# A pre-norm attention and FP4 feed-forward block: the last two head pairs split by query tiles, one move in sixteen handed from SyncE to GpSimd, and all orders laid out anew

## The chip, the cores and the metric

The kernel runs on all 8 cores of one Trainium2 chip, with the same program on each and no traffic between them. Each core has two of the 16 batches of 512 tokens. The metric is the device time of the slowest core in microseconds; one figure stands for the median of several runs.

## The reference, cut to what matters

Everything is float32. `x` has 16 batches of 512 tokens with 128 features.

```python
n = layernorm(x)                                      # no scale, no shift
q, k, v = (einsum('bpd,hdk->bphk', n, W) + b ...)     # 16 heads of 64
s = einsum('bqhk,bKhk->bhqK', q, k) / 8               # causal: keys after the query are masked
z = einsum('bKhk,bhqK->bqhk', v, softmax(s))
x = x + einsum('bqhk,hkd->bqd', z, O) + Ob

n = layernorm(x)
gate, up = fp4_linear(n, w_gate), fp4_linear(n, w_up) # 128 -> 352
x = x + fp4_linear(silu(gate) * up, w_down)           # 352 -> 128
```

`fp4_linear` quantises both operands in blocks of 16 along the contracted dimension: each block is divided by its largest absolute value over 6, rounded to the grid 0, 0.5, 1, 1.5, 2, 3, 4, 6, and multiplied back.

## The kernel before, in words

**Tiling.** A core's 16 heads are taken as 8 pairs, two batches of them, so *pairs* 0 to 15. A batch has four query tiles of 128 tokens. For the feed-forward part a *duo* is two tiles (256 tokens): duos 0 and 1 belong to the first batch, 2 and 3 to the second. The causal mask means that query tile i meets i + 1 key tiles, and the rows of scores are kept in three *chunks*: chunk 0 is tile 3 alone (512 keys), chunk 1 is tile 2 with tile 0 (384 + 128), chunk 2 is tile 1 (256). A function's arguments are the pair, the chunk and the head of the pair (0 or 1).

**The course of one pair.** TensorE projects queries and keys (`project`, L275 to L277, three products each from a high and a low half) and, for eight pairs at a time, values (`vproj`). ScalarE copies them out (`queries`, `keys`, `take_v`). TensorE forms the scores (`scores`, L320); VectorE takes the row maxima while it copies them out of the bank (`row_max`, L819); ScalarE takes exponentials and row sums (`exp`, L627); VectorE inverts the sums (`invert`, L829); GpSimd scales the rows of chunks 0 and 1 (`normalise`, L548), ScalarE those of chunk 2 (L637). The probabilities must now be transposed. VectorE turns them in squares of 32 by 32 (`turn`, L842), and 16 DMAs of 80 KB put the squares in place in `pT` (`move_one`, L214): eleven are issued by SyncE (`moves`) and five by GpSimd (`move`), in float32. For the last pair, 15, TensorE transposes instead (`turn_on_pe`, L330) and ScalarE copies the result to `pT` (`take_turned`, L670), so this pair has neither turns on VectorE nor moves. Then TensorE multiplies values and probabilities (`values`, L350 and L355), ScalarE copies z out (`take_z`, L683), and TensorE adds the pair's share of the output projection to one bank that collects a batch (`oproj`, L447). After eight pairs VectorE adds that bank to the residual (`residual`, L882).

**The feed-forward part of a duo.** VectorE takes statistics, variance and, after a root on GpSimd (`f_root`, L540), the normalised tile (`f_norm`, L913). The quantising of it (`xq_max`, `xq_scale`, `xq_inv`, `xq_unit`, `xq_grid`, `xq_up`, `xq_down`, `xq_set`, and `xq_sign` for a scale) runs on VectorE with some steps on GpSimd. TensorE transposes (`xq_turn`, L395), ScalarE copies, TensorE forms gate and up (`gate_up`, L405 and L407), ScalarE takes a tanh, VectorE the product (`swiglu1`, `swiglu2`), and the same nine steps follow for it (`hq_...`, 704 columns instead of 256). Then `hq_turn` and `down` (L433) on TensorE, `output` (L1021) on VectorE and `store` on SyncE. `warm` and `warm_end` (L290, L296) are transposes whose results nobody reads.

**What sets the order.** Each engine has one list of these steps, written out by hand in its block, and runs it strictly in that order; a step begins with the waits for its semaphores. Seven banks go round in the order in which TensorE's steps take them (`take_bank`), and a step waits for the bank's last reader. SyncE's list is the moves of pair 0, of pair 1 and so on to 14, then the stores. The squares, `pT`, the score rows and z are held twice, for even and odd pairs: `wait_turned` (L216 to L222) lets the moves of pair h begin when its three chunks are turned and the value products of pair h - 2 are done, and `turn` waits for the moves of pair h - 2.

```python
    SYNC_MOVES, ACT_MOVES = 11, 0
    POOL_MOVES = 16 - SYNC_MOVES - ACT_MOVES
    PE_TURNED = (15,)
```

At the end of TensorE's list stand values(12), xq_turn(0), ffn_weights, oproj(12), scores(15, 0), the gate and up steps of duo 0, values(13), the six transposing steps of pair 15 with oproj(13) among them, values(14), values(15), oproj(14), oproj(15), and then only feed-forward steps and warm-up transposes. VectorE's residual(1) waits for oproj(15), and everything of duos 2 and 3 comes behind it.

Of the kernel before, what the change touches and what calls it, by code (L numbers as in the profile page):

```python
# [5 lines left out]
def preln_block_kernel(nc, x, wq, bq, wk, bk, wv, bv, wo, bo, w_gate, w_up, w_down, out):  # L6
# [9 lines left out]
    NB, SEQ, D = x.shape  # L16
# [20 lines left out]
    SYNC_MOVES, ACT_MOVES = 11, 0  # L37
    POOL_MOVES = 16 - SYNC_MOVES - ACT_MOVES

    PE_TURNED = (15,)  # L40
# [13 lines left out]
    with ctx:  # L54
# [101 lines left out]
        z_done, zt_taken, o_done = sem("z_done"), sem("zt_taken"), sem("o_done")  # L156
        res_biased, x1_done = sem("res_biased"), sem("x1_done")
# [36 lines left out]
        def turned_before(h):  # L194

            return len([n for n in range(h) if n not in PE_TURNED])

        def moved_before(h):

            return len([n for n in range(h % 2, h, 2) if n not in PE_TURNED])  # L200

        def wait_moved(eng, h):

            if h in PE_TURNED:
                return
# [4 lines left out]
        def move_one(eng, h, n, moved):  # L210

            d, c = divmod(n, 4)
            g = (c + d) % 4
            eng.dma_start(pT[32 * c:32 * c + 32, h % 2, g, :, :],  # L214
                          squares[h % 2][32 * g:32 * g + 32, c, :, :]).then_inc(moved, 16)

        def wait_turned(eng, h):

            for c in range(3):
                eng.wait_ge(p_turned[c], turned_before(h) + 1)  # L220
# [51 lines left out]
        def _(pe):  # L272
# [51 lines left out]
            def turn_on_pe(h, c, a):  # L324

                pe.wait_ge(p_normed[c], h + 1)
                n = PE_TURNED.index(h) + 1
# [6 lines left out]
            def values(pv):  # L334


                if pv in PE_TURNED:
                    for taken in p_banked_taken:
                        pe.wait_ge(taken, PE_TURNED.index(pv) + 1)
# [3 lines left out]
                wait_moved(pe, pv)  # L343
                halves = [(to[DH * a:DH * a + DH, :].rearrange("p (s g q) -> p s g q", g=4, q=32),
                           pT[:, pv % 2, :, 10 * a:10 * a + 10, :].rearrange("p g s q -> p s g q")) for a in range(2)]
                for j in range(NT):
                    wide = NT - max(j, 1)
                    for a, (z_rows, p_keys) in enumerate(halves):
                        v_keys = v1[:, pv // NPAIR % 2, j, 2 * (pv % NPAIR) + a, :]
                        last = nc.tensor.matmul(z_rows[:, 0:wide, :, :], v_keys, p_keys[:, j:j + 4 * wide - 3:4, :, :],  # L350
                                                start=(j == 0), stop=(j == NT - 1))
# [5 lines left out]
                last.then_inc(z_done, 1)  # L357

# [78 lines left out]
            def oproj(po):  # L437
# [8 lines left out]
                for j in range(NT):  # L446
# [3 lines left out]
                                            stop=(po % NPAIR == NPAIR - 1 and j == NT - 1))  # L450
# [4 lines left out]
            scores(1, 1); project(2, 1); vproj(2); vproj(3); scores(1, 2); vproj(4); vproj(5); scores(2, 1)  # L455
            scores(2, 0); vproj(6); vproj(7); project(3, 1); project(3, 0); scores(2, 2); project(4, 1); scores(3, 0)
# [676 lines left out]
```

## Time and profile before

| | |
|---|---|
| median of 3 runs | 186.83 us (186.68 to 205.27) |
| the profiled execution | 185.09 us, span 183.4 us on its slowest core, 180.7 to 183.4 us over the cores |
| granted TensorE clock | 1.000 on six cores, 0.991 and 0.990 on the two slowest |
| busy | TensorE 170.7 us (93%), VectorE 157.4 (86%), ScalarE 137.9 (75%), GpSimd 114.6 (62%) |
| moves | 165 on SyncE, 75 on GpSimd, 80 KB each |

The span runs from the first to the last instruction of a core; the time holds 1.7 us more. Busy counts the time in which an instruction ran on the engine. Instructions that only issue a DMA are listed for GpSimd as instructions of its own and for SyncE as those of its queue (SPq). Matmuls overlap: one starts before the one ahead has drained, so the length of one is more than its place in line.

### The profile page before, as it was taken

The numbers are of one execution on the slowest core, as the hardware profiler recorded it, in microseconds if no ns is written. First come the engines' busy times: TensorE is split into PE (matmuls) and PEld (weight loads), VectorE is DVE, ScalarE is ACT, GpSimd is POOL, SyncE is SP. The second block draws the span as 40 slices with busy tenths as digits, with TensorE's granted clock in tenths as the row PEclk, the third lists the DMA queues.
The fourth block names the chain that finished last, engine by engine and source line by source line (L and its number), as shares of the span: only waits on it lengthen the run. The fifth ranks groups of instructions, "written<-read, shape, count | busy, mean of one in ns | idle before, by whom it ended". The sixth has DMA issues, their size and how long they took to land.

```text
span 183.4 us, 4226 instructions; the slowest of 8 cores (180.7 to 183.4 us)
## 1 busy us (share of the span) xinstructions
PE 170.7 (93%) x1108; PEld 117.0 (64%) x1108; DVE 157.4 (86%) x498; ACT 137.9 (75%) x394; POOL 114.6 (62%) x206
## 2 busy tenths in 40 slices
PE   4889999999999999999999999999989899789973
PEld 4665566556656756657558556576737687668963
DVE  0595999999989989999998999989979619999980
ACT  2168999999999999999998999997885434031130
POOL 3202636785998987878869997897977444445000
PEclk9969999999999999999999999999999999999999
DMA  4868103675557766767676666775585200000102
GB/s 125 202 145 203 34 5 76 183 211 141 144 163 164 200 163 179 198 163 179 165 199 172 169 181 180 184 209 162 135 206 157 57 0 0 0 2 4 29 11 75
DMA packets 20920, 23.71 MB, mean 129 GB/s; under 512 B 10360, under 2 KB 14416, under 8 KB 20896
## 3 DMA queue, kind: packets, MB, share of 16 engines
q1 hardware_dynamic: 15616, 16.38, 34.3%
q0 software_dynamic: 2400, 6.15, 12.8%
q10 hardware_dynamic: 2880, 0.92, 2.1%
q8 instruction: 9, 0.15, 0.4%
q14 instruction: 15, 0.12, 0.2%
HBM read 3.24 MB, written 0.52 MB: 21 GB/s over the span
## 4 chain that ended last, share of the span: by engine, by line
SPq 42%; PE 29%; ACT 10%; issue 7%; DMA 5%; DVE 3%; POOL 1%; ACTq 0%; POOLq 0%; DVEq 0%
SPq L214 41%; ACT sc L627 5%; PE bank L320 4%; DMA w_in<-in_L_attn_Ks 4%; PE bank L350 3%; PE bank L433 3%; PE bank L275 3%; PE bank L296 3%; PE bank L276 2%; PE bank L277 2%; DMA pT<-w_in 2%; PE bank L405 2%; PE bank L447 2%; PE bank L407 1%; PE bank L330 1%
## 5 line engine op out<-in xcount | busy, mean ns | idle before, releaser
L627 ACT ACTIVATE sc<-sc,negmax 128x384 f32<-128x384 f32 (+3 forms) x128 | 70.5, 562 | 0.0
L819 DVE CUSTOM_DVE_ANT_0 sc<-bank,mask 128x512 f32<-128x512 f32 (+3 forms) x128 | 56.3, 479 | 3.2 <-PE bank L320 2.7
L548 POOL TENSOR_SCALAR sc<-sc,rinv 128x384 f32<-128x384 f32 (+1 forms) x96 | 51.0, 544 | 12.4 <-DVE rinv L829 11.7
L320 PE MATMUL bank<-k_sb,q_sb 64*128 64x384 f32 (+3 forms) x256 | 41.6, 451 | 0.1
L350 PE MATMUL bank<-pT,v 128*64 128x384 f32 (+2 forms) x256 | 37.2, 412 | 2.6 <-issue 1.4
L320 PEld LDWEIGHTS bank<-k_sb,q_sb 64*128 64x128 f32 x256 | 21.3, 186 | 14.5 <-issue 9.8
L350 PEld LDWEIGHTS bank<-pT,v 128*64 128x64 f32 x256 | 17.1, 136 | 14.8 <-issue 10.8
L627 ACT ACTIVATION_READ_ACCUMULATOR sc<-sc,negmax 128x1 f32 x128 | 25.8, 201 | 0.0
L842 DVE STREAM_TRANSPOSE squares<-sc 128x1024 f32<-128x1024 f32 (+1 forms) x24 | 24.1, 1042 | 0.9 <-DMA pT<-squares 0.5
L214 POOL DMA_DIRECT2D pT<-squares x40 | 20.6, 515 | 5.8 <-DVE squares L842 4.0
L842 DVE STREAM_TRANSPOSE w_in<-sc 128x1024 f32<-128x1024 f32 (+1 forms) x21 | 21.6, 1052 | 1.9 <-POOL sc L548 1.7
L214 POOL DMA_DIRECT2D pT<-w_in x35 | 18.1, 518 | 7.0 <-DVE w_in L842 5.8
L447 PEld LDWEIGHTS bank<-wo_sb,zT 128*128 128x128 f32 x128 | 15.6, 191 | 2.6 <-issue 1.3
L447 PE MATMUL bank<-wo_sb,zT 128*128 128x128 f32 x128 | 16.7, 279 | 0.0
L683 ACT ACTIVATE zT<-bank,bcol 128x512 f32<-128x512 f32 x16 | 11.0, 688 | 6.5 <-PE bank L350 6.5
L637 ACT ACTIVATE sc<-sc,rinv 128x256 f32<-128x256 f32 x32 | 14.5, 506 | 0.0
L649 ACT ACTIVATE q_sb<-bank,bcol 128x512 f32<-128x512 f32 x16 | 11.0, 685 | 0.4 <-PE bank L277 0.4
L661 ACT ACTIVATE k_sb<-bank,bcol 128x512 f32<-128x512 f32 x16 | 10.9, 684 | 0.4 <-PE bank L277 0.2
L819 DVE DVE_READ_ACCUMULATOR2_ANT negmax<- 128x1 f32 x128 | 10.5, 82 | 0.0
L535 POOL TENSOR_TENSOR xrstd<-xvar,half_pow 128x4 f32<-128x4 f32 x2 | 2.1, 1026 | 12.9 <-DVE xvar L861 12.9
L693 ACT ACTIVATE v<-bank 128x512 f32<-128x512 f32 x16 | 8.9, 593 | 1.0 <-PE bank L277 0.9
L725 ACT ACTIVATE hqT<-bank 128x512 f32<-128x512 f32 x4 | 2.4, 597 | 9.6 <-PE bank L416 9.6
(120 smaller groups left out, 290.5 us busy)
## 6 DMA issues: line engine op xcount, KB each, us to landing
pT<-squares SPq DMA_DIRECT2D x88, 80.0 KB, 2.5
pT<-w_in SPq DMA_DIRECT2D x77, 80.0 KB, 2.2
pT<-squares POOLq DMA_DIRECT2D x40, 80.0 KB, 2.6
pT<-w_in POOLq DMA_DIRECT2D x35, 80.0 KB, 2.5
w_in<-in_L_attn_Ks SPq DMA_DIRECT2D x2, 256.0 KB, 7.3
wo_sb<-in_L_attn_O SPq DMA_DIRECT2D x1, 512.0 KB, 6.2
out_x<-y_out SPq DMA_DIRECT2D x4, 128.0 KB, 1.9
w_in<-in_L_attn_Qs ACTq DMA_DIRECT2D x1, 256.0 KB, 5.2
```

The source lines that it names most:

```text
L214: eng.dma_start(pT[32 * c:32 * c + 32, h % 2, g, :, :], squares[h % 2][32 * g:32 * g + 32, c, :, :]).then_inc(moved, 16)
L320: last = nc.tensor.matmul(to[a][:, at:at + m], q_sb[rows, hs % 2, P * i:P * i + P], k_sb[rows, hs % 2, 0:m], start=True, stop=True)
L350: last = nc.tensor.matmul(z_rows[:, 0:wide, :, :], v_keys, p_keys[:, j:j + 4 * wide - 3:4, :, :], start=(j == 0), stop=(j == NT - 1))
L447: last = nc.tensor.matmul(acc[:, P * j:P * j + P], zT[:, po % 2, P * (NT - 1 - j):P * (NT - j)], wo_sb[:, po % NPAIR, :], start=(po % NPAI ...
L548: last = nc.gpsimd.tensor_scalar(p, p, rinv[:, h % 2, a, i:i + 1], 1.0, ALU.mult, ALU.mult)
L627: last = nc.scalar.activation(p, p, ACT.Exp, scale=-1.0, bias=negmax[:, he % 2, a, i:i + 1], accum_out=rsum[:, he % 2, a, i:i + 1])
L637: last = nc.scalar.activation(p, p, ACT.Copy, scale=rinv[:, h % 2, a, i:i + 1])
L649: nc.scalar.activation(q_sb[:, pj % 2, :], bank_at["q", pj][:, :], ACT.Identity, bias=bcol[:, r:r + 1]).then_inc(q_taken, 1)
L661: nc.scalar.activation(k_sb[:, pj % 2, :], bank_at["k", pj][:, :], ACT.Identity, bias=bcol[:, r:r + 1]).then_inc(k_taken, 1)
L683: nc.scalar.activation(zT[:, pv % 2, :], bank_at["z", pv][:, :], ACT.Identity, bias=bcol[:, r:r + 1]).then_inc(zt_taken, 1)
L819: last = nc.vector.tensor_tensor_reduce(out=sc[:, h % 2, a, AT[i]:AT[i] + m], in0=bank_at[f"S{c}{a}", h][:, at:at + m], in1=mask[:, SEQ - ...
L842: nc.vector.transpose(squares[ht % 2][:, :, :, :].rearrange("p c (a b) q -> p a b c q", a=2)[:, :, lo // P:hi // P, :, :], sc[:, ht % 2, : ...
```

## The change: what it does

**Moves.** SyncE issues ten moves of a pair and GpSimd six.

**Pairs 14 and 15** (`LATE`) are split by query tiles. Chunk 0 (query tile 3, the one with 512 keys) of both is transposed on TensorE; the other chunks of pair 14 are turned and moved as before, with moves that leave chunk 0 out, and the other chunks of pair 15 are transposed on TensorE as before. `values` for these pairs makes tiles 0 to 2, `oproj` projects tiles 0 to 2 and `residual(1)` waits for those. The copies, value products and projections of tile 3 follow in steps of their own: `values_late` and `oproj_late` on TensorE, `take_z_late` on ScalarE, and `residual_late` on VectorE, which adds the two pairs' share for tile 3 to the residual. Only the statistics of duo 3 wait for it.

**Orders.** All five lists are laid out anew from about pair 0's exponentials on; the steps ahead of them are as they were. GpSimd's `xq_unit(0)`, `xq_set(0)` and `xq_unit(1)` are now on VectorE, `xq_sign(1)` goes the other way, and GpSimd's `res_bias(1)` comes near the end of the attention part.

```diff
-    SYNC_MOVES, ACT_MOVES = 11, 0
+    SYNC_MOVES, ACT_MOVES = 10, 0
-    PE_TURNED = (15,)
+    LATE = (14, 15)
+    PE_TURNED = ((14, 15), (15,), (15,))
+    FULL, EARLY = slice(0, 10), slice(4, 10)
...
-            eng.dma_start(pT[32 * c:32 * c + 32, h % 2, g, :, :],
-                          squares[h % 2][32 * g:32 * g + 32, c, :, :]).then_inc(moved, 16)
+            to = pT[32 * c:32 * c + 32, h % 2, g, :, :]
+            of = squares[h % 2][32 * g:32 * g + 32, c, :, :]
+            if h in LATE:
+                to, of = (t.rearrange("p (a s) q -> p a s q", a=2)[:, :, EARLY, :] for t in (to, of))
+            eng.dma_start(to, of).then_inc(moved, 16)
...
+                one = int(pv in LATE)
-                for j in range(NT):
-                    wide = NT - max(j, 1)
+                for j in range(NT - one):
+                    wide = NT - max(j, 1) - one
...
+            def values_late(pv):
+                n = LATE.index(pv) + 1
+                for a in range(2):
+                    pe.wait_ge(p_banked_taken[a], PE_TURNED[0].index(pv) + 1)
+                to = take_bank("zl", pv, zlt_taken, n)
+                for j in range(NT):
+                    for a in range(2):
+                        v_keys = v1[:, pv // NPAIR % 2, j, 2 * (pv % NPAIR) + a, :]
+                        last = nc.tensor.matmul(to[DH * a:DH * a + DH, 0:P].rearrange("p (g q) -> p g q", q=32), v_keys,
+                                                pT[:, pv % 2, :, 10 * a + j, :], start=(j == 0), stop=(j == NT - 1))
+                last.then_inc(zl_done, 1)
...
-                for j in range(NT):
+                for j in range(NT - (po in LATE)):
                     last = nc.tensor.matmul(acc[:, P * j:P * j + P], zT[:, po % 2, P * (NT - 1 - j):P * (NT - j)],
...
+            def oproj_late(po):
+                pe.wait_ge(zlt_taken, LATE.index(po) + 1)
+                if po == LATE[0]:
+                    take_bank("ol", 0, xl_done, 1)
+                nc.tensor.matmul(bank_at["ol", 0][:, 0:P], zT[:, po % 2, 0:P], wo_sb[:, po % NPAIR, :],
+                                 start=(po == LATE[0]), stop=(po == LATE[-1])).then_inc(ol_done, 1)
...
+            def take_z_late(pv):
+                act.wait_ge(zl_done, LATE.index(pv) + 1)
+                act.wait_ge(o_done, pv - 1)
+                r = 2 * NPAIR + pv % NPAIR
+                nc.scalar.activation(zT[:, pv % 2, 0:P], bank_at["zl", pv][:, 0:P], ACT.Identity,
+                                     bias=bcol[:, r:r + 1]).then_inc(zlt_taken, 1)
...
+            def residual_late():
+                dve.wait_ge(ol_done, len(LATE))
+                dve.wait_ge(x1_done, NB)
+                nc.vector.tensor_tensor(x1[:, NB - 1, NT - 1, :], bank_at["ol", 0][:, 0:P], x1[:, NB - 1, NT - 1, :],
+                                        ALU.add).then_inc(xl_done, 1)
             def f_stats1(fs):
+                if fs == DUOS - 1:
+                    dve.wait_ge(xl_done, 1)
```

The new lists end so. TensorE, from values(10):

```python
            values(10); scores(14, 2); scores(14, 1); oproj(9); oproj(10); values(11); scores(15, 1); ffn_weights()
            oproj(11); scores(15, 2); scores(14, 0); scores(15, 0); xq_turn(0); values(12); gate_up(0, 0)
            gate_up(0, 1); turn_on_pe(15, 1, 0); turn_on_pe(15, 1, 1); values(13); oproj(12); oproj(13)
            turn_on_pe(15, 2, 0); turn_on_pe(15, 2, 1); turn_on_pe(14, 0, 1); values(14); values(15); oproj(14)
            oproj(15); turn_on_pe(14, 0, 0); turn_on_pe(15, 0, 1); turn_on_pe(15, 0, 0); values_late(14)
            values_late(15); xq_turn(1); oproj_late(14); oproj_late(15); hq_turn(0); gate_up(1, 0); gate_up(1, 1)
```

VectorE, around the residual of the second batch:

```python
            hq_max(0); hq_scale(0); hq_inv(0); hq_grid(0); hq_up(0); xq_down(1); hq_down(0); residual(1); f_stats1(2)
            f_stats2(2); f_var(2); f_norm(2); xq_max(2); xq_scale(2); xq_inv(2); residual_late(); f_stats1(3)
            xq_grid(2); f_stats2(3); xq_up(2); f_var(3); xq_down(2); swiglu1(1, 0); swiglu2(1, 0); f_norm(3)
```

GpSimd, from pair 13's moves:

```python
            move(13, 5); move(13, 2); move(13, 1); move(13, 4); normalise(14, 1); normalise(15, 1); move(14, 4)
            move(14, 2); move(14, 1); move(14, 5); move(14, 3); move(14, 0); xq_sign(1); normalise(14, 0); res_bias(1)
            hq_sign(0); normalise(15, 0); hq_unit(0); hq_set(0); f_root(2); xq_set(1); xq_sign(2); xq_unit(2)
```

Behind residual(1) VectorE has the same feed-forward steps as before, in another order and with residual_late. TensorE has 12 and 5 + 5 warm-up transposes placed elsewhere, the last ten behind the last product.

## Rows read from the trace of the kernel before

**Rows 1.** Stages: length, busy us of PE, PEld, DVE, ACT, POOL; clock, DMA, GB/s.

```profile
30.00:126.00 96.00, 96.00 (x637) 61.10 (x637) 91.74 (x304) 93.71 (x279) 78.70 (x147) 1.00 0.67 176
126.00:151.00 25.00, 22.35 (x174) 16.30 (x171) 17.68 (x51) 16.33 (x50) 17.34 (x29) 1.00 0.45 119
151.00:177.30 26.30, 23.76 (x167) 19.86 (x164) 25.58 (x65) 6.53 (x15) 8.54 (x11) 1.00 0.02 6
```

**Rows 2.** The page's chain of waits, shares of the span.

```profile
SPq 42%; PE 29%; ACT 10%; issue 7%; DMA 5%; DVE 3%; POOL 1%; ACTq 0%; POOLq 0%; DVEq 0%
```

**Rows 3.** SyncE's issues in order of time: start, length, what.

```profile
126.97 8.52 SPq L214 DMA_DIRECT2D pT<-w_in  x11
135.67 7.16 SPq L214 DMA_DIRECT2D pT<-squares  x11
```

**Rows 4.** TensorE's waits, 120 to 152 us: total, times, longest.

```profile
PE bank L350 <- issue: 1.4, 2, 0.8
PE bank L350 <- DMA pT<-w_in: 1.3, 1, 1.3
```

**Rows 5.** VectorE in order of time: start, length, line, operation, count, idle before.

```profile
150.94 0.69 DVE L882 TENSOR_TENSOR x_in<-bank,x_in 128x512 f32<-128x512 f32 x1 [4.07 <-PE bank L447]
...
153.98 0.60 DVE L913 TENSOR_SCALAR fn<-x_in,fmv,frstd 128x128 f32<-128x128 f32 x2
...
155.06 0.17 DVE L932 TENSOR_SCALAR xq_rec<-xq_max 128x16 f32<-128x16 f32 x1
...
176.41 0.89 DVE L261 TENSOR_TENSOR hq<-hq_y,hq_scale 128x704 f32<-128x704 f32 x1
...
180.63 0.42 DVE L1021 TENSOR_TENSOR y_out<-bank,x_in 128x256 f32<-128x256 f32 x1 [2.61 <-PE bank L433]
```

**Rows 6.** TensorE in order of time, end of the attention part.

```profile
134.75 0.76 PE L407 MATMUL bank<-wuT,xqT 128*128 128x352 f32 x2
...
142.51 1.04 PE L330 MATMUL bank<-ident,sc 128*128 128x128 f32 x8
144.38 0.87 PE L350 MATMUL bank<-pT,v 128*64 128x384 f32 x4 [0.83 <-issue]
...
148.85 2.05 PE L447 MATMUL bank<-wo_sb,zT 128*128 128x128 f32 x16
```

**Rows 7.** TensorE in order of time, the last turn.

```profile
177.39 0.62 PE L416 MATMUL bank<-ident,hq 128*128 128x128 f32 x4
```

**Rows 8.** The page's DMA issues: count, KB, median us from issue to landing.

```profile
pT<-squares SPq DMA_DIRECT2D x88, 80.0 KB, 2.5
```

**Rows 9.** The line of the moves: ns, least, median and most, by issuing engine.

```profile
L214 SPq DMA_DIRECT2D pT<-w_in x77: 507/591/2187, 36.1 to 134.9; - x77
L214 POOL DMA_DIRECT2D pT<-squares x40: 496/496/751, 29.3 to 136.5; - x40
```

**Rows 10.** Busy us, 50 to 130: all instructions, then the moves' line alone.

```profile
50.00:130.00 80.00, 79.44 (x545) 50.99 (x543) 76.02 (x261) 77.81 (x234) 67.77 (x124) 1.00 0.68 178
...
50.00:130.00 80.00, 27.90 (x55) 1.00 0.68 178
```

**Rows 11.** GpSimd's waits, 50 to 130 us.

```profile
POOL pT L214 <- DVE w_in L842: 4.4, 4, 1.6
POOL sc L548 <- DVE rinv L829: 3.0, 7, 0.7
POOL pT L214 <- DVE squares L842: 2.5, 3, 1.4
```

**Rows 12.** VectorE and GpSimd in order of time, around 138.6 us.

```profile
138.56 1.70 DVE L932 TENSOR_SCALAR xq_rec<-xq_max 128x16 f32<-128x16 f32 x1
...
137.06 3.17 POOL L548 TENSOR_SCALAR sc<-sc,rinv 128x384 f32<-128x384 f32 x6
```

**Rows 13.** ScalarE in order of time, a copy of z.

```profile
148.96 0.69 ACT L683 ACTIVATE zT<-bank,bcol 128x512 f32<-128x512 f32 x1 [1.47 <-PE bank L350]
```

**Rows 14.** GpSimd in order of time, the roots of duos 2 and 3.

```profile
152.96 1.39 POOL L540 TENSOR_TENSOR frstd<-fvar,half_pow 128x2 f32<-128x2 f32 x2 [4.05 <-DVE fvar L905]
```

More of the change, by code:

```diff
@@ L192, in preln_block_kernel, with turned_before @@
         wm, wsc, wrec = (t[:, :, :].rearrange("p a n -> p (a n)")[:, 0:WBLK] for t in (hm, hs, hr))
-        def turned_before(h):
-            return len([n for n in range(h) if n not in PE_TURNED])
+        def turned_before(h, c):
+            return len([n for n in range(h) if n not in PE_TURNED[c]])
         def moved_before(h):
-            return len([n for n in range(h % 2, h, 2) if n not in PE_TURNED])
+            return len([n for n in range(h % 2, h, 2) if n not in PE_TURNED[1]])
         def wait_moved(eng, h):
-            if h in PE_TURNED:
-                return
             eng.wait_ge(p_moved[h % 2], 16 * (SYNC_MOVES + ACT_MOVES) * (moved_before(h) + 1))
@@ L334, in values @@
             def values(pv):
-                if pv in PE_TURNED:
-                    for taken in p_banked_taken:
-                        pe.wait_ge(taken, PE_TURNED.index(pv) + 1)
+                for c, on_pe in enumerate(PE_TURNED):
+                    if pv in on_pe and not (pv in LATE and c == 0):
+                        for a in range(2):
+                            pe.wait_ge(p_banked_taken[2 * c + a], on_pe.index(pv) + 1)
                 if pv % NPAIR == 0:
@@ L1100, in _ @@
-            hq_grid(3); hq_sign(3); hq_up(3); hq_down(3); hq_set(3); output(1); output(2); output(3)
+            row_max(1, 0, 0); turn(0, 1); invert(0, 0); x_low(1); row_max(1, 2, 1); row_max(1, 2, 0); row_max(1, 1, 0)
+            invert(0, 2); row_max(1, 1, 1); keep_low(0, 1); turn(0, 2); turn(0, 0); invert(1, 2); invert(1, 0)
+            row_max(2, 0, 0); row_max(2, 1, 0); row_max(2, 0, 1); turn(1, 2); row_max(2, 1, 1); invert(1, 1)
+            row_max(2, 2, 1); row_max(2, 2, 0); turn(1, 0); turn(1, 1); row_max(3, 2, 0); row_max(3, 0, 0)
@@ new lines, in _ @@
+            turn(9, 2); row_max(11, 0, 1); invert(10, 0); row_max(11, 0, 0); row_max(11, 1, 0); invert(10, 2)
+            row_max(11, 1, 1); turn(10, 1); turn(10, 0); row_max(11, 2, 0); row_max(11, 2, 1); row_max(12, 0, 0)
+            invert(11, 1); row_max(12, 0, 1); turn(10, 2); residual(0); row_max(12, 2, 0); row_max(12, 2, 1)
+            f_stats1(0); f_stats1(1); f_stats2(0); invert(11, 2); row_max(12, 1, 0); f_stats2(1); row_max(12, 1, 1)
+            invert(11, 0); f_var(0); f_var(1); turn(11, 2); turn(11, 1); turn(11, 0); f_norm(0); row_max(13, 2, 0)
@@ new lines, in _ @@
+            xq_up(0); xq_down(0); xq_set(0); row_max(15, 2, 0); invert(14, 2); row_max(15, 2, 1); row_max(14, 0, 0)
+            invert(15, 1); turn(14, 2); turn(14, 1); row_max(14, 0, 1); row_max(15, 0, 0); row_max(15, 0, 1)
+            xq_unit(1); xq_grid(1); xq_up(1); invert(14, 0); invert(15, 2); swiglu1(0, 0); swiglu1(0, 1)
+            swiglu2(0, 0); invert(15, 0); swiglu2(0, 1); hq_max(0); hq_scale(0); hq_inv(0); hq_grid(0); hq_up(0)
+            xq_down(1); hq_down(0); residual(1); f_stats1(2); f_stats2(2); f_var(2); f_norm(2); xq_max(2); xq_scale(2)
```

225 lines of the change are left out of this document (110 added, 115 removed).

## The prediction

> **What bounds the kernel now.** I read the stages first. From 30 to 126 us TensorE is busy for 96.00 of 96.00 us, while VectorE has 91.74 and ScalarE 93.71 [rows 1]: every instruction of the attention part queues behind TensorE, at a granted clock of 1.00. From 126 to 151 us TensorE has 2.65 us free, VectorE 7.3, GpSimd 7.7. From 151 to 177.3 us VectorE is busy for 25.58 of 26.30 us: this last stretch belongs to the feed-forward part of the last three duos.
>
> The chain of waits then seems to contradict this, as it puts 42% of the span on SyncE's DMA issues [rows 2]. SyncE issues eleven moves a pair, at 7.16/11 = 0.65 us each for pair 14, and that list starts at 135.67, right behind the one of pair 13, which took 8.52 us [rows 3]. So SyncE's queue, too, is full up to pair 14. The waits of TensorE say what it costs: 2.7 us, all ahead of the value products (L350), where they wait for moved probabilities [rows 4]. One of the two that are put down to "issue" (0.83 us ahead of 144.38) ends 1.5 us after SyncE's last issue for pair 14 (135.67 + 7.16), so it is a landing as well. Thus TensorE's work bounds the stretch to 126 us, and SyncE costs at most those 2.7 us.
>
> The last stretch starts when the residual sum runs at 150.94 [rows 5], 0.04 us after the last output projection (148.85 + 2.05) [rows 6], and VectorE had been idle for 4.07 us before it. From there VectorE has no gap worth naming until 177.30 (176.41 + 0.89), when it finishes the last quantised tile; what follows is the turn on TensorE (177.39), the down product, the output at 180.63 and the store, which ends at 183.40, 6.10 us later [rows 5, 7].
>
> I call the start of that residual T0 = 150.94. The end is T0 + 26.36 of VectorE + 6.10.
>
> **What the change does to T0.** Work leaves the part ahead of T0 on TensorE:
> - The eight turns of pair 15's longest rows (1.04 us with their drain, some 0.87 where other products follow) go behind T0; four of pair 14's eight new turns come in ahead of it, half of that: -0.87 + 0.44 = -0.43.
> - The value products of pairs 14 and 15 take 148.85 - 144.38 = 4.47 us [rows 6]. 512 of 1280 columns go behind T0: -1.79.
> - The two output projections take 2.05 us; one of four tiles each goes: -0.51.
>
> Together -2.73 us. Scores, exponentials and maxima of those rows stay ahead of T0, only later in their orders.
>
> With ten moves SyncE needs 6.5 instead of 7.16 us a pair, some 9.8 us less over fifteen pairs, so it falls behind TensorE's work no more until its last list. There a wait stays: SyncE may start pair 14 only after the value products of pair 12, and needs ten issues (6.5) and a landing of 2.5 [rows 8], 9.0 us. In the new order TensorE meanwhile has four gate and up products (0.76 each with its drain, some 2.5 in line [rows 6]), 16 turns (1.75), the value products of pair 13 (half of 4.47, so 2.2) and two projections (2.05): 8.5 us. So 0.5 of the 2.65 us stays and 2.15 is recovered. The bounds are 0 and 2.65; I take a value near the upper end because the queue that causes the waits is the one relieved.
>
> That gives T0 - 4.9 us if nothing new is late.
>
> **GpSimd pays for SyncE.** It takes 15 more moves at 496 ns [rows 9]. From 50 to 130 us it is busy for 67.77 of 80 us, 27.90 of these in 55 moves [rows 10]. Eleven more cost 5.5 us; three quantising steps of the first duos go to VectorE, two of them in this stretch. So of 12.2 us not busy about 7 are left, the spaces between instructions included. It waited 9.9 us for VectorE there [rows 11]; a queue that is later waits less, so most of the added 5 us eats waiting. The cost to TensorE lies between 0 (all of it eats waiting) and 5 us (each microsecond reaches the normalised rows, the turns and the moves behind them). Nearest to the rows is the lower end, as the 9.9 us of waits exceed the load; with waits that can't be shifted I take 0.8 us.
>
> **VectorE, ScalarE.** VectorE loses one turn of pair 14 ahead of T0 (about 1 us) and gets three quantising steps of 128x256 from GpSimd, at 0.42 (the output's row has this size) 1.3 us. One such danger shows: a tensor_scalar on VectorE took 1.70 us from 138.56, where the next duo's took 0.17 [rows 5], and ended with GpSimd's row scaling at 140.2 [rows 12]. If all three new steps stood like that, 4.6 us would be added; VectorE's 7.3 us free between 126 and 151 us hold it, and I cost it at nothing. Without that cover up to 4.6 us would come ahead of T0. ScalarE gets two more copies of turned rows and, in place of two full copies of z, two pairs of shorter ones; a full copy is 0.69 [rows 13], so less than 2.8 us. Between 126 and 151 us it has 8.7 us free [rows 1]. Nothing. SyncE's moves of pair 14 carry fewer bytes in more pieces: nothing, as its queue has room.
>
> The new orders between 30 and 126 us I cost at nothing: TensorE had no idle time to give back there, and the same products have to run.
>
> **Behind T0.** TensorE first has 12 turns (1.3), the late value products (1.8) and the late projection (0.5); with the last copy of z between them the late sum is ready about 3.9 us after T0. VectorE needs the residual, statistics, variance, GpSimd's root, normalisation, maximum and inverse of the first duo before it asks for that sum: about 1.5 us from the residual to the variance of one duo (2.0 for two, as the root starts at 152.96), 0.8 for the root, and 1.45 from normalisation (153.98) over the scale (155.06 + 0.17) to the inverse, 3.75 us [rows 5, 14]. So the late sum arrives about when it is asked for. Two things are new on VectorE's path. It now runs the variance of one duo and then has nothing until the root: half of 1.39 [rows 14] plus a hand-over, 0.8 us; before, two products of another duo covered it. And the late residual, 128x128: above 0 and below 0.42, I take 0.25. Sum +1.05 us, and no other step changes number in this stretch. The moved warm-up turns on TensorE cost nothing: VectorE's work covers them, and the ten behind the last product lie beside output and store. If that cover were gone, ten turns would cost 1.1 us.
>
> **Sum.** -2.73 - 2.15 + 0.8 + 1.05 = -3.0 us. The profiled execution had 183.40 us of span in 185.09 us; it would become 180.4 in 182.1. The median of the runs before is 186.83, 1.74 above the profiled one, so the forecast there is 183.8.
>
> **Rivals.**
> 1. *GpSimd becomes the bound.* Its in-order queue holds the row scaling of a pair behind six moves; where these wait for VectorE's turns, scaling and with it the next turns are late. For it: GpSimd was 85% busy from 50 to 130 us and comes to 91% (73.3 of 80) if nothing else left its queue. Against it: 9.9 us of waiting to fill. It decides from where the added 5 us no longer fit into waits; then TensorE, which has no slack to 126 us, loses them: -4.88 + 5 + 1.05 = +1.2 us, 188.0, and 190.5 if VectorE, at 91.74 of 96 us, loses half as much again behind the late scaling. The Trainium skill (SBUF — State Buffer, section "SBUF: two separate sides") says that a DMA issued from GpSimd can't have its descriptors written while VectorE holds the port pair which the two share; by that rule this rival would be dearer. The moves on GpSimd show 751 ns at most against a median of 496 [rows 9], so the trace bears out little of it.
> 2. *The whole gain.* Nothing of GpSimd's load reaches TensorE, all 2.65 us come back: -2.73 - 2.65 + 1.05 = -4.3, 182.5. For it: SyncE, the cause of the only waits, is relieved. Against it: the list of pair 14 still takes 9.0 us.
> 3. *SyncE's relief is idle and the late part is late.* The waits of 2.65 us stay in other places, and the late sum comes 1.5 us after it is asked for: -2.73 + 0.8 + 1.05 + 1.5 = +0.6, 187.4. For it: by my count the late sum has no slack.
> 4. *The change does less than it says,* as the pair order stays bound by long issues on SyncE (up to 2187 ns [rows 9]): about -1.0, 185.8.
>
> **Chances.** Forecast (183 to 185.5) 0.44, whole gain 0.22, rival 3 0.12, rival 4 0.06, GpSimd 0.16. A measurement can tell about 2%, 3.7 us. Faster by more: rival 2 on its better side and the forecast's edge, 0.25. Slower by more (above 190.5) needs the dear form of rival 1 or several lists out of step, 0.15. Within: 0.60. The range runs from 181.6, past the whole gain, to 189.2, inside the dear form of rival 1.
>
> **What would show it.** T0 (the residual) 4 us earlier against the span's start; SyncE with gaps between its lists; TensorE without waits before value products except ahead of pair 14's; VectorE idle about 0.8 us ahead of the first normalisation behind T0 and not ahead of the late residual; T0 to the end 33.5 instead of 32.46 us. I am wrong if TensorE shows gaps between 30 and 126 us, if GpSimd's waits vanish while VectorE waits for its scaling, or if VectorE stands behind T0.

## The result, and the profile after

The changed kernel takes 185.39 us in the median of 15 runs (183.58 to 203.07), against 187.21 us of the kernel before on the same chip: a ratio of 0.9895, 95% interval 0.9854 to 0.9936, about 2.0 us less. Six more runs of it later gave 0.9894 [0.9853, 0.9935]. The comparisons leave disturbed runs out; as the first profile of the changed kernel is one of these, the rows below come from a later one of the same kernel, 184.97 us with a span of 183.2 us on its slowest core, core 4.

By the slowest cores alone these two profiled executions (185.09 and 184.97 us) would show no change. The spans of one run differ by 4 us, as two cores of this one show:

```profile
core 3: 179.2 us, clock 1.000
core 4: 183.2 us, clock 0.991
```

The cores start their first projection at different times, 10.3 us (core 3) and 11.7 us (core 4) behind the start of the span, and on some the granted clock is lower at first. In the page of core 4, in tenths over 40 slices of 4.6 us, that shows in the third and fourth slice and nowhere later:

```profile
PEclk9987999999999999999999999999999999999999
```

So I cut each core's span in three: the *head* from its first projection to its first value product, the *body* from there to T0, and the *tail* from T0 to the end. Means over the eight cores of each profile, with the time within the body in which TensorE did nothing, up to 25 us ahead of T0 (mid) and in those 25 us (late):

| kernel | head | body | tail | body + tail | idle mid | idle late |
|---|---|---|---|---|---|---|
| before | 28.36 | 110.82 | 32.46 | 143.28 | 0.09 | 2.14 |
| changed | 28.50 | 107.34 | 34.39 | 141.73 | 0.85 | 0.65 |

The body is 3.5 us shorter, the tail 1.9 us longer; 1.6 us remain, inside the measured interval (1.2 to 2.7 us). Two other profiles of the changed kernel give 107.34 for the body too, with tails of 34.35 and 34.36. Between the cores of one profile the body varies by 1.5 us (after) and 2.1 us (before), the tail by 0.1. The head varies most: from 27.35 us to 28.92 in the changed kernel's profile, where every core with a mean clock of 0.991 has about 28.9, and from 27.83 to 29.34 in that of before.

**The stages after**, with the columns of [rows 1], cut at this core's T0 of 148.83:

```profile
30.00:126.00 96.00, 94.93 (x636) 62.36 (x634) 91.73 (x310) 94.31 (x285) 84.55 (x156) 1.00 0.64 172
126.00:148.83 22.83, 21.35 (x165) 15.42 (x164) 18.19 (x51) 16.04 (x46) 19.29 (x34) 1.00 0.46 125
148.83:177.10 28.27, 26.60 (x208) 22.63 (x207) 26.07 (x67) 8.70 (x20) 9.28 (x12) 1.00 0.02 6
```

TensorE, which had no idle time from 30 to 126 us, now has 1.07 us, and GpSimd is busy for 84.55 instead of 78.70 us. The page's chain of waits, which had 42% on SyncE's queue [rows 2], no longer has that queue in it:

```profile
PE 39%; POOL 7%; issue 7%; ACT 5%; DVE 4%; POOLq 0%; ACTq 0%; DVEq 0%
```

By itself this shows little. The shares add up to 62%, as this chain is followed back only to 67 us, and in the kernel before the chains of cores 4 to 7 have at most 0.3% on SyncE's queue, though TensorE waits for moves there too. The lists and the waits say more.

SyncE's lists in order of time (start, length) have spaces of 0.39 and 0.43 us between the first three, where they stood back to back in [rows 3] (0.18 us); the last two still begin right behind the list ahead of them (0.17 and 0.11 us):

```profile
106.79 6.32 SPq L219 DMA_DIRECT2D pT<-squares  x10
113.50 7.45 SPq L219 DMA_DIRECT2D pT<-w_in  x10
121.38 6.37 SPq L219 DMA_DIRECT2D pT<-squares  x10
127.92 8.49 SPq L219 DMA_DIRECT2D pT<-w_in  x10
136.52 6.42 SPq L219 DMA_DIRECT2D pT<-squares  x10
```

TensorE's waits from 30 to 150 us (total, times, longest):

```profile
PE bank L359 <- issue: 1.4, 2, 0.9
PE bank L280 <- ACT zT L717: 0.4, 1, 0.4
PE bank L325 <- ACT k_sb L694: 0.2, 1, 0.2
PE bank L359 <- DMA pT<-w_in: 0.2, 1, 0.2
```

The first row is what is left of [rows 4]; the last, at 47.8 us, is there on three cores. The other two are new and recur on all eight cores: a projection waits for a bank until ScalarE has copied z out of it, and scores wait for ScalarE's copy of the keys. TensorE does not wait for GpSimd there, which I come back to.

**Behind T0**, VectorE in order of time, to be held against [rows 5]:

```profile
148.83 0.69 DVE L925 TENSOR_TENSOR x_in<-bank,x_in 128x512 f32<-128x512 f32 x1 [1.46 <-PE bank L470]
...
151.36 0.90 DVE L965 TENSOR_SCALAR fn<-x_in,fmv,frstd 128x128 f32<-128x128 f32 x2 [0.84 <-POOL frstd L572]
...
153.13 0.23 DVE L932 TENSOR_TENSOR x_in<-bank,x_in 128x128 f32<-128x128 f32 x1
...
172.47 0.88 DVE L266 TENSOR_TENSOR hq<-hq_y,hq_scale 128x704 f32<-128x704 f32 x1
...
175.32 0.89 DVE L266 TENSOR_TENSOR hq<-hq_y,hq_scale 128x704 f32<-128x704 f32 x1
...
180.09 0.42 DVE L1073 TENSOR_TENSOR y_out<-bank,x_in 128x256 f32<-128x256 f32 x1 [2.59 <-PE bank L456]
```

and TensorE:

```profile
152.25 0.71 PE L481 MATMUL bank<-wo_sb,zT 128*128 128x128 f32 x4
...
171.02 3.00 PE L301 MATMUL bank<-ident 128*128 128x128 f32 x26
173.86 0.60 PE L439 MATMUL bank<-ident,hq 128*128 128x128 f32 x4
...
176.88 0.60 PE L439 MATMUL bank<-ident,hq 128*128 128x128 f32 x4
```

VectorE idles 0.84 us for the root, and not ahead of the late residual at 153.13, whose sum TensorE finished at 152.96. The tail's 1.9 us come from three places. From T0 to the last quantised tile (175.32 + 0.89) are 27.38 us, 1.02 more than before. The last turn then starts at 176.88, 0.67 us behind that tile, where it was 0.09 before [rows 5, 7]: +0.58. And from the start of the last output to the end are 3.11 us (183.20 - 180.09), where it was 2.77: +0.34, of which the steps between the last turn and that output give 0.03 back.

### The profile page after: what moved, and what is told of

It reads as the page before. It is cut to its first block, busy times and chain, and to the rows that moved or that the text cites. A ratio compares the mean times of both kernels' runs of the same rounds, so it can differ in the third digit from the quotient of the medians.

```text
span 184.7 us, 4373 instructions; the slowest of 8 cores (178.7 to 184.7 us)
## 1 busy us (share of the span) xinstructions
PE 173.0 (94%) x1140; PEld 121.9 (66%) x1140; DVE 156.7 (85%) x500; ACT 139.2 (75%) x398; POOL 121.1 (66%) x219
## 4 chain that ended last, share of the span: by engine, by line
PE 38%; POOL 7%; issue 6%; ACT 5%; DVE 4%; POOLq 0%; ACTq 0%; DVEq 0%
PE bank L325 8%; PE bank L359 8%; PE bank L301 5%; PE bank L470 4%; PE bank L456 3%; ACT sc L660 3%; PE bank L428 2%; PE bank L280 2%; PE bank L430 2%; POOL sc L580 1%; POOL pT L219 1%; PE bank L281 1%; PE bank L282 1%; POOL hq_y L618 1%; PE bank L365 1%
## 5 line engine op out<-in xcount | busy, mean ns | idle before, releaser
L660 ACT ACTIVATE sc<-sc,negmax 128x512 f32<-128x512 f32 (+3 forms) x128 | 70.6, 569 | 0.0
L862 DVE CUSTOM_DVE_ANT_0 sc<-bank,mask 128x384 f32<-128x384 f32 (+3 forms) x128 | 55.9, 477 | 1.9 <-PE bank L325 1.8
L325 PE MATMUL bank<-k_sb,q_sb 64*128 64x256 f32 (+3 forms) x256 | 40.9, 450 | 0.5 <-ACT k_sb L694 0.2
L359 PE MATMUL bank<-pT,v 128*64 128x384 f32 (+2 forms) x248 | 35.5, 406 | 1.3 <-issue 1.3
L325 PEld LDWEIGHTS bank<-k_sb,q_sb 64*128 64x128 f32 x256 | 22.7, 188 | 15.4 <-issue 10.7
L219 POOL DMA_DIRECT2D pT<-squares x48 | 24.8, 518 | 8.1 <-DVE squares L885 5.3
L885 DVE STREAM_TRANSPOSE squares<-sc 128x1024 f32<-128x1024 f32 (+1 forms) x23 | 23.2, 1038 | 1.2 <-POOL sc L580 1.2
L219 POOL DMA_DIRECT2D pT<-w_in x42 | 21.3, 508 | 2.9 <-DVE w_in L885 1.8
L717 ACT ACTIVATE zT<-bank,bcol 128x512 f32<-128x512 f32 (+1 forms) x16 | 10.8, 677 | 4.3 <-PE bank L359 4.3
L301 PE MATMUL bank<-ident 128*128 128x128 f32 x83 | 9.9, 273 | 0.0
```

The lines of the kernel that those rows point to most:

```text
L219: eng.dma_start(to, of).then_inc(moved, 16)
L301: nc.tensor.transpose(acc[:, 0:P], ident[:, :], ident[:, :])
L325: last = nc.tensor.matmul(to[a][:, at:at + m], q_sb[rows, hs % 2, P * i:P * i + P], k_sb[rows, hs % 2, 0:m], start=True, stop=True)
L359: last = nc.tensor.matmul(z_rows[:, one:one + wide, :, :], v_keys, p_keys[:, at:at + 4 * wide - 3:4, :, :], start=(j == 0), stop=(j == NT ...
L660: last = nc.scalar.activation(p, p, ACT.Exp, scale=-1.0, bias=negmax[:, he % 2, a, i:i + 1], accum_out=rsum[:, he % 2, a, i:i + 1])
L717: nc.scalar.activation(zT[:, pv % 2, at:SEQ], bank_at["z", pv][:, at:SEQ], ACT.Identity, bias=bcol[:, r:r + 1]).then_inc(zt_taken, 1)
```

## The experiments

Each row is a mean over the eight cores of one profile, in us. In two of these runs, the split alone and the changed kernel with eleven moves, cores 4 to 7 had a granted clock of 0.97 to 0.98 also from 50 to 130 us; so the body and TensorE's idle time in it are given for cores 0 to 3, which had 1.00 there in every run.

| run | body | tail | body, idle mid and late, cores 0 to 3 | ratio to before, or the one time |
|---|---|---|---|---|
| before | 110.82 | 32.46 | 111.34, 0.17, 2.56 | |
| changed | 107.34 | 34.39 | 107.32, 0.81, 0.64 | 0.9895 [0.9854, 0.9936] |
| split alone | 108.41 | 34.22 | 108.45, 0.12, 2.67 | 1.0046 [1.0005, 1.0087] |
| ten moves alone | 112.84 | 32.75 | 112.80, 2.49, 1.71 | 1.0145 [1.0082, 1.0208] |
| changed, eleven moves | 110.25 | 34.03 | 109.82, 1.51, 2.95 | 1.0044 [1.0008, 1.0080] |
| fewer warm-ups | 107.70 | 33.95 | | 184.04 us |
| no trailing warm-ups | 107.68 | 34.35 | | 186.06 us |
| GpSimd swap | 107.45 | 34.11 | | 185.99 us |
| filled root wait | 107.49 | 34.12 | | 185.21 us |
| three edits together | 107.45 | 33.62 | | 0.9873 [0.9820, 0.9925] |
| the same, padded | 107.38 | 33.32 | | 0.9837 [0.9744, 0.9931] |

**The body: which part of the change is worth what.** The first run has the two pairs split, with eleven moves and, up to residual(1), the lists of before without turn(14, 0); TensorE's continues as shown.

```diff
-    SYNC_MOVES, ACT_MOVES = 10, 0
+    SYNC_MOVES, ACT_MOVES = 11, 0
...
+ values(14); values(15); oproj(14); oproj(15); turn_on_pe(14, 0, 1); turn_on_pe(14, 0, 0)
+ turn_on_pe(15, 0, 1); turn_on_pe(15, 0, 0); values_late(14); values_late(15)
```

> The old orders with eleven moves on SyncE up to the residual of the second batch, but with the split of pairs 14 and 15, and the changed kernel's order behind it. Theory: the split alone takes 2.5 to 2.7 us off the body (about 108.2 on average, from 110.8) and brings the whole tail of 34.35; time 0.7 us less than before, 0.996 of it. Rival: the gain of the body comes from the relief of SyncE and the orders; body stays at 110 to 111 and the time is 1 to 2 us above before (1.005 to 1.01).

On cores 0 to 3 the body fell by 2.89 us, and TensorE's idle time stayed (0.12 and 2.67): what left the body is work, and the waits for SyncE are all still there. The tail rose by 1.76 us. Body and tail together are 0.65 us shorter over all cores, yet the measured time was no better than before: this profile's heads are 0.84 us longer, and five of its eight cores have a mean clock of 0.981 or 0.982. Over the runs compared the mean span of a core is 183.8 us against 183.6 of the kernel before on that chip, at mean clocks of 0.988 and 0.990; what takes the 0.65 us back is not shown.

The second takes the ten moves alone; GpSimd's sixth stands right behind its fifth of each pair, as here for pair 0.

```diff
-    SYNC_MOVES, ACT_MOVES = 11, 0
+    SYNC_MOVES, ACT_MOVES = 10, 0
...
+ move(0, 5)
```

> The old kernel and orders, but ten moves a pair on SyncE, and the sixth on GpSimd right behind the other five. Theory of the prediction: the waits ahead of value products at the end of the attention part fall from 2.2 us (mean over the cores) to about 0.7, body 109.3, tail 32.45, time 0.992 of before. Rival: GpSimd is the next to be late, its load of 5 us reaches TensorE, body 111 to 115 and time 1.00 to 1.02.

It is slower, by 1.45%. The waits of its slowest core from 50 to 130 us (total, times, longest):

```profile
DVE w_in L842 <- POOL sc L548: 2.7, 4, 1.2
PE bank L350 <- DMA pT<-w_in: 2.6, 2, 1.7
...
DVE w_in L842 <- DMA pT<-w_in: 1.8, 1, 1.8
...
POOL sc L548 <- DVE rinv L829: 0.5, 2, 0.3
```

GpSimd no longer waits for VectorE's inverses (3.0 us in [rows 11], 0.5 here); VectorE waits for GpSimd's scaling and for moves instead, and TensorE's idle time before the last 25 us grows from 0.17 to 2.49 us. The moves that TensorE waits for are GpSimd's: SyncE's lists have spaces of 1.4 and 2.1 us among them between 110 and 140 us (core 0), and on core 3 each of TensorE's three long waits ends 0.13 us after one of GpSimd's moves, the last of its pair to land. This is the mechanism of rival 1 of the prediction, in the old orders.

The third is the changed kernel with eleven moves on SyncE; GpSimd's sixth goes from all fifteen pairs, as here from pair 13.

```diff
-    SYNC_MOVES, ACT_MOVES = 10, 0
+    SYNC_MOVES, ACT_MOVES = 11, 0
...
-            move(13, 5); move(13, 2); move(13, 1); move(13, 4); normalise(14, 1)
+            move(13, 2); move(13, 1); move(13, 4); normalise(14, 1)
```

> The changed kernel with eleven moves on SyncE and five on GpSimd. Theory: the relief of SyncE is worth 0.7 to 1.5 us of the body: 108 to 108.8 in place of 107.3, and the waits stand ahead of the value products of pairs 13 and 14; time 0.995 of before. Rival: with the new orders the sixth move makes no difference, body 107.3, time 0.99. If the new orders lean on it, body 109.5 or more and no gain is left.

SyncE is full again, list behind list:

```profile
113.23 7.97 SPq L219 DMA_DIRECT2D pT<-w_in  x11
121.36 6.86 SPq L219 DMA_DIRECT2D pT<-squares  x11
128.38 7.89 SPq L219 DMA_DIRECT2D pT<-w_in  x11
136.39 7.41 SPq L219 DMA_DIRECT2D pT<-squares  x11
```

and TensorE's late idle time is 2.95 us instead of 0.64. Of its waits before that, the 0.2 to 0.4 us ahead of a projection at about 70 us are here as in the changed kernel, so they come from the new orders; the 0.23 us ahead of scores at about 87 us are not, so they go with the ten moves; and some 1.0 us ahead of the value products at 124.8 us are here alone.

By cores 0 to 3, then: the split takes 2.9 us out of the body. On it the new orders alone lose 1.4 (108.45 to 109.82), and the relief of SyncE in the new orders wins 2.5 (109.82 to 107.32), where in the old orders it lost 1.5. Those two only work together. New orders means all five lists and the three quantising steps that went to VectorE; which of these matters was not tried apart, nor were the old lists laid out for ten moves or the new ones for eleven. These three runs are from another chip than the profiles of before and of the changed kernel, but that is not the difference: the changed kernel without its trailing warm-ups, from that chip too, has a body of 107.54 us on cores 0 to 3.

**The tail: 26 warm-ups in the way.** The last turns but one, those of duo 2, wait in TensorE's list behind 26 transposes that nobody reads. In the list before, these 26 stood ahead of the turn of duo 1; now that turn and `down(1)` come first, so more warm-ups have a new place than the 12 and 5 + 5 named with the change.

```diff
- down(1); warm_end(26); hq_turn(2); down(2); hq_turn(3); down(3)
+ down(1); warm_end(20); hq_turn(2); down(2); hq_turn(3); down(3)
```

> Six of the 26 warm-up transposes ahead of the turn of duo 2's last tile are left out. Theory: these transposes hold that turn (0.5 us late) and through it the last turn; tail falls from 34.35 to about 33.85 us. Rival: VectorE's last quantised tile alone sets the end; tail stays within 0.1 of 34.35. Should the clock fall for want of them, tail grows.

The tail fell by 0.40 us, from the 34.35 of the changed kernel's two other profiles, against which these single edits are held. With 26 the turn of duo 2 starts at 173.86, 0.51 us after its tile is done (172.47 + 0.88); with twenty it starts 0.06 us after (TensorE, then VectorE, of the run's slowest core):

```profile
170.56 2.35 PE L301 MATMUL bank<-ident 128*128 128x128 f32 x20
172.95 0.66 PE L439 MATMUL bank<-ident,hq 128*128 128x128 f32 x4
```

```profile
172.01 0.88 DVE L266 TENSOR_TENSOR hq<-hq_y,hq_scale 128x704 f32<-128x704 f32 x1
```

The granted clock stayed at 1.00 there. Between the last two turns lie 3.0 to 3.1 us in every profile, for turn, copy, down product and next turn, so a late turn of duo 2 makes the last one late. Even with twenty the last turn starts 0.26 us behind its tile: VectorE's last two tiles now end 2.86 us apart, less than those 3.0, where it was 3.21 before.

**The trailing ten.**

```diff
- hq_turn(3); down(3); warm_end(5); warm_end(5)
+ hq_turn(3); down(3)
```

> The changed kernel without the ten transposes behind its last product. If they hold up the end, the 0.3 us by which the last output stands further from the end than before (3.09 against 2.77 us) go, and tail is 34.05; if it is the store, tail stays at 34.35.

The tail stayed at 34.35 us. The ten transposes behind the last product cost nothing, as predicted, and are not the cause of the 0.3 us behind the last output.

**The first normalisation.** It took 0.90 us for two instructions, 0.60 before [rows 5], while GpSimd ran `xq_set(1)` from 151.31 to 151.92.

```diff
- hq_set(0); f_root(2); xq_set(1); xq_sign(2)
+ hq_set(0); xq_set(1); f_root(2); xq_sign(2)
```

> On GpSimd the last quantising step of duo 1 goes ahead of the root of duo 2 and no longer runs beside the first normalisation on VectorE. Theory of a port held by GpSimd: the first two normalisations take 0.60 us again in place of 0.90, tail 34.35 - 0.3 = 34.05. Rival: they are slow because they follow the root at once; they stay at 0.90 and tail at 34.35.

With nothing on GpSimd beside it, it takes its 0.60 again, though it still follows the root at once, and the tail is 0.24 us shorter:

```profile
152.66 0.60 DVE L965 TENSOR_SCALAR fn<-x_in,fmv,frstd 128x128 f32<-128x128 f32 x2 [0.84 <-POOL frstd L572]
```

The Trainium skill (SBUF — State Buffer, section "SBUF: two separate sides") calls the port pair that VectorE and GpSimd share an exclusive lock, held for a whole instruction by whichever starts first. The trace agrees with it: the first of the two instructions took 0.65 us in place of 0.35 and ended 0.09 us behind GpSimd's.

**The wait for the root.** The residual is cut in two halves, so that VectorE has something to do while GpSimd takes the root.

```diff
- residual(1); f_stats1(2); f_stats2(2); f_var(2); f_norm(2)
+ residual_a(); f_stats1(2); f_stats2(2); f_var(2); residual_b(); f_stats1a(3); f_norm(2)
...
- residual_late(); f_stats1(3)
+ residual_late(); f_stats1b(3)
```

> The residual of the second batch is split: tiles 0 and 1 first, then statistics and variance of duo 2, then tiles 2 and 3 and the first statistic of duo 3 while GpSimd takes the root. Theory that VectorE's idle gap of 0.84 us behind the variance is on the path: about 0.5 us of the gap and of the work is hidden, tail about 33.85. Rival: another wait takes its place (the late residual or GpSimd's scaling step), tail stays at 34.2 to 34.4.

The wait fell from 0.84 to 0.18 us, but the tail by only 0.23, as VectorE is busy for 0.32 us more from T0 to the last quantised tile: the halves cost 0.42 us each where the whole took 0.69, and duo 3's two statistics taken apart 0.29 each where the pair took 0.49.

**Three edits together, and the changed kernel beside them.** The edits are those of the fewer warm-ups, the swap and the filled wait.

> The changed kernel with three edits of the end at once: twenty warm-up transposes in place of 26 ahead of the turn of duo 2, GpSimd's xq_set(1) ahead of the root of duo 2, and the residual of the second batch in two halves with a statistic between variance and normalisation. Theory (the three costs lie one behind the other on the way from the residual to the end): from the residual to the end 34.35 - 0.40 - 0.24 - 0.23 = 33.5 us, from the first value product to the residual 107.3 to 107.7 as in the changed kernel; time 0.8 us under the changed kernel's beside it, ratio to the kernel before about 0.985. Rival (they overlap, as VectorE or the warm-ups hold the end whichever is later): 33.9 to 34.1 us, and 0.3 us under the changed kernel.

> The changed kernel again, as the partner of the run with three edits of the end. Both theories: from the residual to the end 34.3 to 34.4 us as a mean over the cores, from the first value product to the residual 107.3 us, ratio to the kernel before 0.985 to 0.994.

The tail is 33.62 us, 0.73 less than those 34.35; the sum of the three was 0.87. They lie one behind the other, as the theory had it: on five cores the tail is 33.51 or 33.52 us, within 0.04 of the sum, though the late residual, which had been asked for just behind its sum, is now early there and waits for TensorE (core 3):

```profile
151.30 0.60 DVE L990 TENSOR_SCALAR fn<-x_in,fmv,frstd 128x128 f32<-128x128 f32 x2 [0.18 <-POOL frstd L572]
...
153.19 0.29 DVE L955 TENSOR_TENSOR x_in<-bank,x_in 128x128 f32<-128x128 f32 x1 [0.34 <-PE bank L481]
```

The 0.14 us lost in the mean come mostly from cores 1 and 5 (33.81 and 33.96 us). There the residual starts as early as GpSimd's `hq_set(0)`, on the others 0.5 to 1.1 us later; so GpSimd takes the root without a break behind the `xq_set(1)` that the swap put ahead of it, and VectorE waits 0.62 us for it instead of 0.18.

The median is 184.56 us (three runs, 184.28 to 184.68) against 185.06 us (five) of the changed kernel; the two ratios' intervals overlap. An earlier run of the changed kernel gave a single time and the profile that was the partner of the first edits; its tail is 34.36 us.

> The changed kernel once more, for a second trace. Body is the stretch from the first value product to the residual of the second batch, tail from there to the end; both are read on every core. If the two hold the gain and the loss, body stands near 107.3 us and tail near 34.35 us on all cores again (before: 109.5 to 111.6 and 32.45), and only the start up to the first value product (37 to 42 us) differs from core to core. If the first trace was a chance, body or tail differ from it by more than 0.5 us on most cores.

**The last 0.3 us.** The kernels with ten SyncE moves a pair take 3.1 us from the last output to the end, the one with ten moves alone among them (its tail is 0.29 us over that of before), and those with eleven take 2.8. In the former a small transfer stands behind the last output data, on the queue that carries instructions; in the latter the last of that queue comes some 20 us before the end. That holds on all cores of every profile here. In the experiment SyncE gets fifteen small DMAs while it has nothing else to do, on top of the three edits.

```diff
+            def filler():
+                for n in range(15):
+                    sp.dma_start(pad[:, 16 * n:16 * n + 16], ident[0:32, 0:16]).then_inc(padded, 16)
- moves(13); moves(14); store(0)
+ moves(13); moves(14); filler(); store(0)
```

> The kernel with three edits of the end, and SyncE's list lengthened again by fifteen small DMAs of 2 KB behind the moves of pair 14, where SyncE has nothing else to do until the first store. In all profiles of kernels with ten SyncE moves a pair, an 8 KB transfer of the queue that carries instructions stands about 1.5 us behind the last output data, and from the last output to the end it takes 3.1 us; in those with eleven it is not there and this takes 2.8 us. Theory (SyncE's shorter program ends where its last instructions have to be fetched at the very end): the transfer goes, from the last output to the end 2.8 us, from the residual to the end 33.62 - 0.31 = 33.3 us. Rival (GpSimd's longer program or the ten moves themselves set it, or it costs nothing): the transfer stays, 3.1 us and 33.6 us.

The tail is 33.32 us, 0.30 less, as the theory said. What moved, in 40 slices of 0.15 us; first the changed kernel from 180.0 us on, its last output started at 180.09:

```profile
GB/s 0 0 0 0 0 0 0 0 0 75 290 290 209 10 0 0 0 0 0 0 0 0 0 0 0 55 0 0 0 0 0 0 0 0 0 0 0 0 0 0
```

then the padded one from 178.5 us on, its last output started at 178.60, and SyncE's list of small DMAs:

```profile
GB/s 0 0 0 0 0 0 0 0 0 55 294 290 222 14 0 0 0 0 0 0 0 0 0 0 0 0 0 0 0 0 0 0 0 0 0 0 0 0 0 0
```

```profile
142.33 10.35 SPq L543 DMA_DIRECT2D pad<-ident  x15
```

The lone slice of 55 GB/s, 8 KB some 1.8 us behind the data, is gone; with the padding the last such transfer stands at about 150 us, beside other work. So what SyncE's program holds is the cause, and not the ten moves as such or GpSimd's longer program, which stayed. One point of my theory doesn't hold: the transfer lands 0.5 us *behind* the last instruction of the span (183.75 against 183.20), so the end does not wait for its bytes. The trace shows where the time goes: into a gap between SyncE's last instructions (operation, count, ns, first and last start), here of the changed kernel and then of the padded one:

```profile
L56 SPq COMPARE_BRANCH  x1: 38/38/38, 182.5 to 182.5; - x1
L56 SPq DRAIN  x1: 68/68/68, 182.9 to 182.9; - x1
```

```profile
L56 SPq COMPARE_BRANCH  x1: 38/38/38, 180.9 to 180.9; - x1
L56 SPq DRAIN  x1: 7/7/7, 181.1 to 181.1; - x1
```

From branch to drain are 0.47 us on every core of the changed kernel and 0.17 in the padded one and in that of before. The ten moves alone have their gap one instruction earlier, ahead of the branch (0.37 us for 0.05). A gap that moves by an instruction with the kernel, and a transfer that comes and goes with it, fit a place where SyncE's program crosses into its next part; that it is this is argued. The filling was DMAs, so a cause in the number of SyncE's DMAs instead of its instructions is not ruled out by a run.

Its runs give 183.04 to 183.27 us (three), ratio 0.9837 to the kernel before: the best version here, though its interval still overlaps that of the changed kernel. A part of its lead is its heads, 27.83 us in the mean, as seven of its eight cores had a mean clock of 1.000.

## Why the prediction was right and wrong

The forecast was 183.8 us, 3.0 less than before; the time was 185.39, some 2.0 less. That is within 2%, the likeliest class, and inside the range, but at the far edge of the forecast's own band (183 to 185.5). By its steps:

- **Work that leaves the body: right.** Turns, value products and projections were put at -2.73 us. Over all cores, body less idle time fell from 108.59 to 105.84, by 2.75.
- **SyncE's relief: the mechanism was right, the size was not.** I took 2.65 us of waits from the slowest core and forecast 2.15 of them back. The mean over the cores was only 2.14 to begin with, and 0.65 stays instead of 0.5: ahead of pair 14's value products as forecast, and on core 4 ahead of pair 13's too, where one list took 8.49 us. So 1.49 came back.
- **GpSimd's load: the number was right for a wrong reason.** I charged 0.8 us for scaling that comes late. TensorE's new idle time is 0.76 us (0.85 - 0.09), but for most of it TensorE waits for ScalarE's copies. The 0.23 us ahead of the scores go with the ten moves, so GpSimd may stand behind those; that is not shown. What I missed is that the price of the load depends on the orders. From 50 to 130 us GpSimd is busy for 72.02 of 80 us, near the 73.3 of rival 1, and in the run of ten moves alone just as much (71.75 on core 0); but there, in the old orders, TensorE lost 2.3 us mid-body.
- **"The new orders between 30 and 126 us I cost at nothing": wrong.** TensorE full for 96.00 of 96.00 us meant that an order could only lose there, and the wait at about 70 us shows that it did. I had named gaps of TensorE in this stretch as what would prove me wrong. And without the relief the new orders lose 1.4 us, which no term of the sum held.
- **T0 to the last quantised tile: right, in part by luck,** +1.02 us for +1.05; the root 0.84 for 0.8, the late residual 0.23 for 0.25, its sum 4.13 us after T0 and asked for 4.30 after (forecast 3.9 and 3.75). Within it stand 0.30 us that I did not foresee, GpSimd beside the first normalisation. They are offset by the second one, which had stood beside GpSimd before (0.87 us at 155.44) and now takes 0.60 (at 156.07).
- **"The moved warm-up turns cost nothing": wrong for the 26, right for the ten.** VectorE's work was said to cover them; but the 26 hold the turn of duo 2, whose tile is done 0.51 us before they are. The last turn is then 0.58 us later behind its tile than before, and six fewer give 0.40 back.
- **Behind the last output I had no term.** +0.31 us, in a gap between SyncE's last instructions that comes with its shorter program.

The sum of these misses: 0.66 us of waits not recovered (1.49 for 2.15), 0.58 and 0.31 us of tail; -3.0 + 1.55 is -1.45 us, and the profiles show -1.55. Most of the waits for SyncE did go; more than half of what this and the split gave (3.5 us) was then lost behind T0, 1.05 us of it as forecast and 0.89 where I had looked at VectorE's own path and not at what else ends at the end. Of the rivals, the first is real, but in these runs it belongs to the old orders. The second's condition did not arise, as 0.65 us of the waits stayed, nor did the third's, as the late sum was in time. The fourth, -1.0 us from long issues on SyncE, is as near to the measured -2.0 as my -3.0, and one list with such issues did cost core 4 some 0.52 us; but more than half of what is missing lies behind T0 and not at SyncE.

What stays open: why ScalarE's copies come late in the new orders by just those 0.4 and 0.2 us, what in the new orders makes the sixth move on GpSimd cheap, and what sets the granted clock in the head, by which two profiles of one kernel differ more than these kernels do.

## What to carry to other kernels

When an in-order queue is relieved by giving its work to another in-order engine, the orders can decide the sign: the same move in sixteen cost 1.5 us of body in the old lists and won 2.5 in the new ones, though which of the five lists does it was not tried. Read a stretch that ends the kernel to its very end, on all engines: here VectorE's chain was forecast to 0.03 us while TensorE's warm-ups and SyncE's last instructions lost 0.9. And with eight cores that start at different times, compare stretches between events of one core, as means over the cores, before trusting the slowest core's time.

## What the runs showed of the hardware

- A gap among an engine's last instructions can cost time at the end of a kernel: SyncE's was 0.47 us in place of 0.17, and fifteen DMAs of 2 KB in an idle stretch of its list removed it. The Trainium skill (Runtime: NRT & Kernel Launch, section "Instruction fetch mechanics") says that crossing a block boundary of a program costs one bump of a DMA queue, mostly hidden. If the gap is that, it was hidden at about 150 us in the padded kernel, and not at the end of the changed one.
- SyncE's issues have a few long ones among them: 592 ns in the median, 1732 ns at most in the changed kernel, so that one list of ten took 8.49 us where others took 6.2 to 7.5. Behind that list pair 13's value products stood 0.52 us on core 4.
- Two normalising instructions on VectorE took 0.90 us beside GpSimd's `xq_set(1)` and 0.60 without, and a scale of 128x44 1.11 us (140.43) beside GpSimd's `res_bias(1)`, where the next took 0.18. Only the first lay on the path.
